# Attention and feed-forward layer: the remaining output tiles ahead of the first feed-forward product

## The diff under test

TensorE now works through the whole rest of `work` before the first `f1(0, 0)`, and VectorE takes and settles all of them, and finishes the quantisation of the second row tile, before the first `sums(0, 0)`. Before, it did no piece after quarter 0 of the product, three after quarter 1, three after quarter 2 and the other eleven after quarter 3. ScalarE, GpSimd and SyncE keep their programs; ScalarE's has the four GELUs and squares of tile 0 ahead of moving the second tile's transposes out of PSUM.

```diff
-AFTER = (range(0), range(0, 3), range(3, 6), range(6, len(REST)))
...
 # TensorE
+            for _ in work:
+                pass
             for i in range(4):
                 f1(0, i)
-                for n in AFTER[i]:
-                    for _ in range(REST[n]):
-                        next(work)
-            for _ in work:
-                pass
             for t in range(NTIL):
...
 # VectorE
+            while taken < NTILES:
+                take(taken)
+                settle(taken)
+                taken += 1
+            for _ in ahead[-1]:
+                pass
             for i in range(4):
                 sums(0, i)
-                for n in AFTER[i]:
-                    if taken < NTILES:
-                        take(taken)
-                        settle(taken)
-                        taken += 1
-            for _ in ahead[-1]:
-                pass
             e.wait_ge(sem["x1_pool"], NTIL)
```

## The program it belongs to

```python
def _layernorm(x, axis=-1, eps=1e-5):
    m = jnp.mean(x, axis=axis, keepdims=True)
    v = jnp.var(x, axis=axis, keepdims=True)
    return (x - m) / jnp.sqrt(v + eps)
# attention
qkv = jnp.einsum('bse,ehd->bshd', x, qkv_w) + qkv_b
q, k, v = jnp.split(qkv, 3, axis=-1)
logits = jnp.einsum('bqhd,bkhd->bhqk', q, k) / sqrt(64)      # causal mask
attn = jnp.einsum('bhqk,bkhd->bqhd', softmax(logits), v)
attn = jnp.einsum('bqhd,hde->bqe', attn, out_w) + out_b
# feed-forward
h = layernorm(x, ln1_w, ln1_b)
h = bitlinear(h, w1, b1)
h = jax.nn.gelu(h, approximate=False)
h = layernorm(h, ln2_w, ln2_b)
out = bitlinear(h, w2, b2)
# the layer
x = _layernorm(x + attn(x), axis=-1)
x = _layernorm(x + ffn(x), axis=-1)
```

## Baseline

| | before |
|---|---|
| time, median of 3 | 1382.37 us (1381.23 to 1384.23) |
| the profiled execution's own time | 1381.39 us |
| its span, slowest core | 1379.8 us |
| mean granted TensorE clock, that core | 0.962 |
| PE, DVE, ACT, POOL busy | 89%, 60%, 60%, 14% |

### One profiled run, no edit

One profiled execution on the slowest core, in us unless ns is written; L12 is line 12 of the kernel. 1 busy time (PEld: TensorE's weight loads), 2 busy tenths in 40 slices (PEclk: granted clock), 3 DMA queues, 4 the chain that ended last, 5 costly groups with the idle time before them and its releaser, 6 DMA issues.

```text
span 1379.8 us, 29848 instructions; the slowest of 8 cores (1366.9 to 1379.8 us)
## 1 busy us (share of the span) xinstructions
PE 1227.9 (89%) x9988; PEld 603.7 (44%) x9988; DVE 822.1 (60%) x1141; ACT 830.1 (60%) x1074; POOL 195.7 (14%) x311
## 2 busy tenths in 40 slices
PE   4989999999999999999998893699999899999974
PEld 1445455555555555555544441244444344444432
DVE  1332246767656565555614453877888888888862
ACT  0145667878778788888886420365555566655542
POOL 3000000000000000000113453211111121111111
PEclk9999999999999999999998897799999999999996
DMA  9920226847645347445643335122211122222112
GB/s 137 165 68 1 47 76 186 255 147 234 162 123 162 93 135 170 139 135 156 160 116 138 138 124 105 28 48 64 47 46 47 47 56 52 56 67 47 46 47 61
DMA packets 107101, 142.55 MB, mean 103 GB/s; under 512 B 72400, under 2 KB 80592, under 8 KB 104528
## 3 DMA queue, kind: packets, MB, share of 16 engines
q1 hardware_dynamic: 101856, 118.62, 30.4%
q0 software_dynamic: 4960, 19.92, 9.0%
q10 hardware_dynamic: 144, 2.10, 0.4%
HBM read 126.99 MB, written 16.78 MB: 104 GB/s over the span
## 4 chain that ended last, share of the span: by engine, by line
PE 52%; DVE 19%; issue 10%; ACT 8%; DMA 6%; POOL 3%; DVEq 0%; POOLq 0%; ACTq 0%; SPq 0%
PE pf L566 15%; PE psS L630 12%; PE psA L654 9%; PE pf L579 8%; PE psA L720 4%; DVE absp L1048 4%; DMA xr<-xq 4%; ACT gt L802 3%; ACT sqj L809 2%; DVE gt L1043 2%; DVE gt L1045 2%; DMA xT<-xt 2%; PE psS L701 2%; DVE gt L1041 2%; DVE hp L1016 1%
## 5 line engine op out<-in xcount | busy, mean ns | idle before, releaser
L765 ACT ACTIVATE ptb<-psS 128x1024 bf16<-128x1024 f32 (+7 forms) x640 | 540.8, 875 | 205.7 <-PE psS L636 82.2
L654 PEld LDWEIGHTS psA<-vv,ptb 128*128 128x128 bf16 x4352 | 212.1, 98 | 125.9 <-issue 20.8
L566 PE MATMUL pf<-xT,wkq_s 128*128 128x512 bf16 x768 | 245.4, 395 | 22.2 <-POOL st L415 13.5
L701 PE MATMUL psS<-w1s,q1T 128*128 128x512 fp8e4 x1024 | 232.4, 384 | 32.6 <-DVE hp L1016 31.6
L720 PE MATMUL psA<-w2s,q2T 128*128 128x512 fp8e4 x1024 | 231.3, 385 | 22.5 <-DMA q2T<-q2b 22.5
L630 PE MATMUL psS<-qT,kT 64*128 64x512 bf16 (+7 forms) x1280 | 227.7, 351 | 20.1 <-ACT ptb L765 15.7
L654 PE MATMUL psA<-vv,ptb 128*128 128x65 bf16 x4352 | 234.9, 194 | 6.6 <-DVE an L999 5.8
L701 PEld LDWEIGHTS psS<-w1s,q1T 128*128 128x128 bf16 x1024 | 99.2, 99 | 162.7 <-issue 51.4
L720 PEld LDWEIGHTS psA<-w2s,q2T 128*128 128x128 bf16 x1024 | 100.8, 99 | 144.5 <-issue 30.5
L786 ACT ACTIVATE q<-gt,absp 128x1024 f16<-128x1024 bf16 x64 | 71.1, 1137 | 121.4 <-DVE absp L1054 121.4
L579 PE MATMUL pf<-wv_s,xT 128*128 128x512 bf16 x512 | 138.9, 389 | 5.5 <-DVE vv L923 2.9
(11 more groups left out here) (93 smaller groups left out, 1059.4 us busy)
## 6 DMA issues: line engine op xcount, KB each, us to landing
stage<-w1t SPq DMA_DIRECT2D x64, 512.0 KB, 4.9
stage<-w2t SPq DMA_DIRECT2D x64, 512.0 KB, 5.2
wspill<-tern SPq DMA_DIRECT2D x64, 128.0 KB, 2.3
xr<-xq SPq DMA_DIRECT2D x16, 512.0 KB, 4.3
out<-xr SPq DMA_DIRECT2D x16, 512.0 KB, 2.9
xT<-xt POOLq DMA_DIRECT2D x7, 1024.0 KB, 43.1
w1s<-wspill SPq DMA_DIRECT2D x4, 1024.0 KB, 7.1
w2s<-wspill SPq DMA_DIRECT2D x4, 1024.0 KB, 6.2
```

What stands on the lines that cost most here:

```text
L566: i = e.matmul(bank[:, :], wkq[:, o:o + 128], x, start=(ec == 0), stop=(ec == EC - 1))
L654: i = e.matmul(psA[:, h * 512 + c * 65:h * 512 + (c + 1) * 65], ptb[:, po:po + 128], vv[:, vo + 65 * h:vo + 65 * (h + 1)], start=(kb == 0 ...
L701: r = e.matmul(psS[i % 2][:, nn * 512:(nn + 1) * 512], q1T0[:, k * 128:(k + 1) * 128] if t == 0 else q1T[:, (t % 2) * E + k * 128:(t % 2) ...
L765: i = e.activation(bass.AP(ptb, (g % 3) * 1024 + noff(g), [[3 * 1024, 128], [512, 2], [1, w]]), bass.AP(psS[g % 2], noff(g), [[1024, 128], ...
```

## Expected

It took a loop between residual DMA loads and GpSimd, not TensorE or VectorE, to pace the last output tiles. The exposed product and tail delay the norm: 1382.4 + 17 = 1399.4 us; predicted 1399.5 us, range 1392 to 1407 us.

## On the chip

The kernel now needs 1.1% more time.

| | before | after |
|---|---|---|
| time, median | 1382.37 us (1381.23 to 1384.23, 3 runs) | 1397.7 us (1396.97 to 1398.27, 4 runs) |
| ratio | 1 | 1.0109, 95% interval 1.0089 to 1.0129 |
| span of the profiled execution, slowest core | 1379.8 us (core 5) | 1396.3 us (core 2) |
| PE, DVE, ACT, POOL busy | 89%, 60%, 60%, 14% | 87%, 59%, 59%, 14% |

What follows compares the result with a forecast made beforehand.

Steps and rivals of the forecast that it cites:

- The output tiles can't finish sooner: Last output tiles behind attention: put ahead, they still end near 868.5 us, held by loads, GpSimd order and second q1 tile.
- The way I had named in which the time could stay: Output tiles bring the load loop forward past the 14.35 us jam, finishing about 17 us earlier; end about 1382 us; chance 0.04.
- The product and its tail were free before: Tile 0's first feed-forward product: its four quarters, with bias, GELU and square, ran inside the load loop's waits, costing nothing.
- The norm slips by 17.2 us: Tile 0's second norm, begun at 872.28 us before, starts at 889.5 us, behind the product and 3.8 us of tail.
- The next two terms, of opposite sign: Around tile 0's second norm: later q1 move may cost 1 to 3 us, GpSimd's moved addition may return 1 to 2.
- ScalarE moves q1 later, 1 to 3 us: Next tile's first product: ScalarE moves its q1 only after tile 0's last square, which may cost 1 to 3 us.
- GpSimd's addition no longer beside the norm, 1 to 2 us back: Tile 0's second norm: GpSimd's addition no longer runs beside it, which may give 1 to 2 us back.
- Nothing is made up behind: From tile 0's second product on: TensorE is nearly always busy, so the 17 us slip stays to the end.

## Looking back

### Why the prediction was right: the hidden product became exposed

**Main cause.** Behind attention the stretch is paced by a loop: a residual tile is loaded only when a normalised tile has freed its buffer, and GpSimd waits for the load in its fixed order. In the old order the four quarters of tile 0's first product, with bias, GELU and square, lay between the output tiles, beside these waits. The timeline before (start us, us, engine, line, operation):

```profile
796.84 7.07 PE L701 MATMUL psS<-w1s,q1T 128*128 128x512 fp8e4 x32
...
811.30 4.86 PE L701 MATMUL psS<-w1s,q1T 128*128 128x512 fp8e4 x16
...
814.17 2.34 POOL L467 TENSOR_TENSOR xr<-xr,obr 128x1024 f32<-128x1024 f32 x1 [3.99 <-DMA xr<-xq]
...
821.18 3.62 PE L701 MATMUL psS<-w1s,q1T 128*128 128x512 fp8e4 x16
...
822.77 2.34 POOL L467 TENSOR_TENSOR xr<-xr,obr 128x1024 f32<-128x1024 f32 x1 [4.15 <-DMA xr<-xq]
...
844.04 2.34 POOL L467 TENSOR_TENSOR xr<-xr,obr 128x1024 f32<-128x1024 f32 x1 [14.56 <-DMA xr<-xq]
...
847.53 2.72 PE L613 MATMUL pf<-wo_s,attnT 128*128 128x512 bf16 x6 [10.04 <-DVE xr L939]
```

There TensorE was through the product at 824.8 us, 46 us before the last normalised tile, and still had to stand 10.04 us in front of an output tile. In the new order TensorE, which takes its matmuls in order, stands up to 13.8 us in front of an output tile with the product behind it, and runs the product only after the last piece. The step from the last normalised tile to the second norm of tile 0 grew from 1.4 us to 15.4 to 17.0 us (median 16.7), which is the measured loss of about 15 us (1382.4 to 1397.7 us). With two quarters ahead of the pieces and two behind, the step was 8.5 to 11.0 us and the kernel took 1.0076 times the time before. VectorE's order was changed together with TensorE's, and no run separates the two.

The Trainium skill, TensorE: Matmul & The Clock Gate, section Step-by-step: what each phase is for, says that matmuls stay in program order and only weight loads are pulled ahead; the trace agrees, with the 13.8 us in which the product's 64 matmuls wait behind an output tile.

**"The output tiles can't finish sooner": right.** The last normalised tile started at 871.7 us, against 870.9 us. The way I had named in which the time could stay, output tiles that bring the loop forward, did not come about. With GpSimd's loads of the ln rows (the weights and biases of the norms) issued two tiles later, the last two residual loads took 4 to 6 us and not up to 14, the last normalised tile came 7.3 us earlier in the old order and 9.1 us in the new, and the kernels took 1373.7 us and 1388.5 us: a gap of 14.8 us stayed. The loop sets the pace in either order, and the slow residual load in it is a matter by itself.

**"The product and its tail were free before": right.** With half of tile 0's first product left out, the old order took 0.9989 times its time (0.9969 to 1.0008), while in the new order the step to the norm shrank by about 4 us, from 16.7 us to about 12.7 us.

**"The norm slips by 17.2 us": right in kind, the product over-sized by 2.2 us.** The norm slipped by 15.9 us, from 872.3 to 888.2 us. For the product I had taken 9.94 us for two quarters and 3.61 us for each other one, 17.2 us in all, from the next tile's product in the old order. The product took 14.9 us: its first quarter 4.6 us, on a clock that was just coming up, and the other three 3.45 us each, by the distances between the starts of VectorE's bias additions. The 9.94 us had more of the low clock in them: the granted clock was 0.71 over that stretch before, and 0.94 over the 14.9 us after. The tail of bias, GELU and square took the 3.8 us it was given; I had called the one that I read it from, 884.04 to 887.81 us, that of the last quarter, while it was that of the next tile's second one, of the same length. The pieces, on another core than the profiled one of before, ended 0.8 us later than assumed, and so the norm began at 888.2 us, where the sum had 889.5 us. The next two terms, of opposite sign, were left out of the sum as if they cancelled; neither came to more than 0.4 us, so that part of the number's nearness is luck.

**"ScalarE moves q1 later, 1 to 3 us": too large.** q1 is the quantised second row tile, the input of the next tile's first product. TensorE did wait 5.1 us for it, but only 0.4 us of that reached VectorE's norm. With q1 moved ahead of the GELUs the kernel took 1396.5 us (1.0118 times the time before, against 1.0109), and TensorE stood 5.7 us two quarters later. VectorE's program was the path there.

**"GpSimd's addition no longer beside the norm, 1 to 2 us back": wrong.** The addition of b2 follows in GpSimd's program on the power (for the reciprocal root of the variance) that the same norm asks for, so it moved with the norm: at 890.09 us it ran for 2.14 us, and VectorE's scaling beside it, from 890.23 us, took 2.54 us as before, against 0.80 us for the second one. I had read the overlap from the times and not from the wait that makes it. The Trainium skill, SBUF — State Buffer, section SBUF: two separate sides, says that GpSimd and some VectorE instructions (those in a two-port performance mode, or with two inputs in SBUF) take an exclusive lock on a shared port pair, and that the one that starts first holds it for its whole instruction. The 2.54 us against 0.80 us, with the addition started 0.14 us earlier, agree with it, though no run here took the addition away.

**"Nothing is made up behind": right.** From the second product to the end it is 481.3 to 482.5 us before and 481.4 to 482.9 us after.

### What to carry to other kernels

When a stretch is paced by a loop outside the engine, the independent work between its pieces is filler, and putting the pieces "first" doesn't speed them up: it turns filler into path. Look at what released the step that comes after both. Here it was the last x1 tile in the old order and ScalarE's last square in the new one, and the loss was the new releaser's lateness. An idle of one engine (5.1 us for q1) should be followed to the step that ends last before it is priced, for here it was worth 0.6 us at most between the norm and the second product.

### What the runs showed of the hardware that I had not expected

The residual load of 512 KB that was issued just behind the loads that spread the ln rows over the partitions took 14.35 us before and 12.21 us after, and the next one 3.7 us in both. With the ln loads issued two tiles later, the last two residual loads took 3.9 and 5.0 us in the old order, and 0.6% of the whole time was gained (ratio 0.9938). What it is that slows the one load beside the others, no run here shows.

The clock of the exposed product was better than its long idle time led me to expect. Over 830 to 870 us TensorE was busy for 13.2 of 40 us with a granted clock of 0.55, most of it at the 1.2 GHz level (0.50); over the next 20 us it was 0.93. Only the first quarter of the product was longer, by 4.6 - 3.45 = 1.2 us, at a granted clock of 0.79; the other three ran at 1.00, the 2.4 GHz level. Behind the 5.1 us wait for q1 that followed, the next tile's first quarter took 6.45 us, at 0.56. The views of the windows, after (us, PE, PEld, DVE, ACT, POOL busy, PEclk, DMA share, GB/s):

```profile
830.00:870.00 40.00, 13.15 (x39) 4.55 (x38) 12.16 (x26) 0.00 (x0) 15.45 (x19) 0.55 0.49 105
870.00:890.00 20.00, 14.87 (x65) 6.38 (x64) 6.33 (x13) 11.34 (x19) 2.36 (x4) 0.93 0.00 1
```
